# Embedding sums in a DLRM tower: indirect gathers that add in SBUF, in place of a VectorE reduce

### What is the reference?

```python
e = jnp.stack([tbl_0[ids[:, 0]], ..., tbl_38[ids[:, 38]]], axis=1)      # (2048, 39, 64)
f_sigma = jnp.sum(e, axis=1)                                            # (2048, 64)
p = (f_sigma[:, :, None] * f_sigma[:, None, :]).reshape(B, 64 * 64)
z = p @ p_weight                                                        # (2048, 256)
h = jnp.concatenate([z, dense_ctx], axis=1)                             # (2048, 272)
h = jnp.maximum(h @ W_top1 + b_top1, 0.0)                               # 512
h = jnp.maximum(h @ W_top2 + b_top2, 0.0)                               # 256
y = h @ W_top3                                                          # (2048, 1)
```

### Which lines change?

The gathers of a tile write to three places ("lanes") of 64 floats and no longer to 17. The first gather of a lane copies, and each later one adds to what is there; it waits until the gather before it in that place has landed. Gathers of four tiles (at the end of two) are interleaved table by table. VectorE then sums three blocks a tile, for four tiles at a time at two visits, and for two tiles at a time at the end. The ring of six slots goes; every tile has its own place.

```diff
-GATHER_SLOTS = 6
+LANES = 3
+GATHER_GROUPS = ((0, 4), (4, 8), (8, 12), (12, 14), (14, 16))
...
-SUM_VISITS = (7, 12, 17, 21, N_HOT + 2, N_HOT + 5, N_HOT + 8, N_HOT + 10, N_HOT + 14, N_HOT + 17, N_HOT + 20)
+SUM_VISITS = (N_HOT - 1, N_HOT + 10)
...
-        gathered = sb("gathered", [P, GATHER_SLOTS, COLD, EMB], fp32)
+        added = sb("added", [P, TILES, LANES, EMB], fp32)
...
-        tile_landed = [sem(f"tile_landed{i}") for i in range(GATHER_SLOTS)]
-        slot_free = sem("slot_free")
+        rows_landed = [[sem(f"rows_landed{i}_{lane}") for lane in range(LANES)] for i in range(CHUNK_TILES)]
+        lanes_summed = sem("lanes_summed")
...
+        def rows_before(t, g):
+
+            lane = g % LANES
+            return t // CHUNK_TILES * len(range(lane, COLD, LANES)) + g // LANES
...
-            sp.dma_start(index[:, 0, :], ids_tiles[:, 0, :]).then_inc(index_landed[0], 16)
+            sp.dma_start(index[:, 0:CHUNK_TILES, :], ids_tiles[:, 0:CHUNK_TILES, :]).then_inc(index_landed[0], 16)
...
-            for t in range(TILES):
-                if t < 2:
-                    pool.wait_ge(index_landed[t], 16)
-                if t >= GATHER_SLOTS:
-                    pool.wait_ge(slot_free, t - GATHER_SLOTS + 1)
+            for first, end in GATHER_GROUPS:
                 for g, f in enumerate(cold):
-                    nc.gpsimd.indirect_dma_start(
-                        out=gathered[:, t % GATHER_SLOTS, g, :], out_offset=None, in_=tables[f],
-                        in_offset=bass.IndirectOffsetOnAxis(ap=index[:, t, g:g + 1], axis=0),
-                    ).then_inc(tile_landed[t % GATHER_SLOTS], 16)
+                    for t in range(first, end):
+                        if g == 0 and t in (0, CHUNK_TILES):
+                            pool.wait_ge(index_landed[t // CHUNK_TILES], 16)
+                        landed = rows_landed[t % CHUNK_TILES][g % LANES]
+                        if rows_before(t, g):
+                            pool.wait_ge(landed, 16 * rows_before(t, g))
+                        nc.gpsimd.indirect_dma_start(
+                            out=added[:, t, g % LANES, :], out_offset=None, in_=tables[f],
+                            in_offset=bass.IndirectOffsetOnAxis(ap=index[:, t, g:g + 1], axis=0),
+                            compute_op=ALU.add if g >= LANES else ALU.bypass,
+                        ).then_inc(landed, 16)
...
-            def sum_tile(t):
-                slot = t % GATHER_SLOTS
-                dve.wait_ge(tile_landed[slot], (t // GATHER_SLOTS + 1) * 16 * COLD)
-                nc.vector.tensor_reduce(cold_sum[:, t, 0, :], gathered[:, slot, :, :].rearrange("p g e -> p e g"),
-                                        AX.X, ALU.add).then_inc(slot_free, 1)
-                dve.wait_ge(slot_free, t + 1)
+            def sum_lanes(t):
+                for lane in range(LANES):
+                    dve.wait_ge(rows_landed[t % CHUNK_TILES][lane], 16 * rows_before(t + CHUNK_TILES, lane))
+                nc.vector.tensor_reduce(cold_sum[:, t, 0, :], added[:, t, :, :].rearrange("p l e -> p e l"), AX.X, ALU.add)\
+                    .then_inc(lanes_summed, 1)
+                dve.wait_ge(lanes_summed, t + 1)
                 nc.vector.tensor_copy(cold_sum[:, t, 1, :], cold_sum[:, t, 0, :]).then_inc(tile_summed, 1)
...
                 if v in SUM_VISITS:
-                    sum_tile(SUM_VISITS.index(v))
+                    for t in range(CHUNK_TILES):
+                        sum_lanes(SUM_VISITS.index(v) * CHUNK_TILES + t)
...
-            sum_tile(11)
+            for t in range(2 * CHUNK_TILES, 3 * CHUNK_TILES):
+                sum_lanes(t)
...
-                    if c == 2 and k in (10, PAIR_TILES):
-                        sum_tile(12 if k == 10 else 13)
-                    if c == 3 and k in (8, PAIR_TILES):
-                        sum_tile(14 if k == 8 else 15)
+                    if c in (2, 3) and k == PAIR_TILES:
+                        for t in GATHER_GROUPS[c + 1][0], GATHER_GROUPS[c + 1][1] - 1:
+                            sum_lanes(t)
```

More of the change, by code:

```diff
@@ L311, in _ @@
             load_table(2)
-            sp.dma_start(index[:, 1:TILES, :], ids_tiles[:, 1:TILES, :]).then_inc(index_landed[1], 16)
+            sp.dma_start(index[:, CHUNK_TILES:TILES, :], ids_tiles[:, CHUNK_TILES:TILES, :]).then_inc(index_landed[1], 16)
             sp.wait_ge(ids_cast, 1)
```

### Where does the old version spend its time?

How to read it: one execution, slowest core, us unless ns; L and a number is a source line. 1 busy time by engine, 2 the same in 40 slices (tenths; PEclk the granted TensorE clock), 3 DMA queues, 4 the chain that set the end, 5 groups by cost and what they waited for, 6 DMA issues and landing times.

```text
span 437.1 us, 4339 instructions
## 1 busy us (share of the span) xinstructions
PE 383.7 (88%) x1316; PEld 245.9 (56%) x1316; DVE 282.3 (65%) x467; ACT 239.1 (55%) x199; POOL 284.6 (65%) x276
## 2 busy tenths in 40 slices
PE   0788698877878869999999899899999999999798
PEld 0566576655656545656545466575543444487585
DVE  3999989898885768999633475869611562063340
ACT  2399889696986656677755767556331003202102
POOL 5777777887877777777777777777777776000000
PEclk9999989899998889999999999999999999999899
DMA  7679889653453897653439567231177712320520
GB/s 172 155 234 264 245 207 229 172 157 75 132 119 89 198 234 175 155 130 98 119 96 235 112 162 191 59 92 24 26 163 159 180 37 64 95 84 0 145 73 0
DMA packets 40711, 58.55 MB, mean 134 GB/s; under 512 B 11773, under 2 KB 18913, under 8 KB 40624
## 3 DMA queue, kind: packets, MB, share of 16 engines
q1 hardware_dynamic: 31984, 49.35, 42.2%
q0 software_dynamic: 8704, 8.93, 11.0%
HBM read 56.97 MB, written 1.15 MB: 133 GB/s over the span
## 4 chain that ended last, share of the span: by engine, by line
PE 63%; DVE 19%; ACT 7%; DMA 5%; issue 4%; SPq 2%; DVEq 0%; ACTq 0%
PE z_ps L761 24%; PE acc_ps L680 22%; DVE onehot L512 10%; PE h_ps L734 6%; ACT onehot L400 5%; PE z_ps L725 4%; PE h_ps L725 3%; DVE cold_sum L539 3%; DVE codes L522 2%; DMA ids_bc<-ids_rows 2%; DVE halves L502 2%; PE acc_ps L742 1%; DMA s_rows<-s_sb 1%; SPq L283 1%; DVE prod L588 1%
## 5 line engine op out<-in xcount | busy, mean ns | idle before, releaser
L374 POOL DMA_INDIRECT gathered<-in_tbl,index x272 | 284.4, 1045 | 85.0 <-issue 82.6
L680 PE MATMUL acc_ps<-onehot,halves 125*128 125x512 f32 x744 | 197.6, 419 | 45.7 <-DVE onehot L512 27.6
L400 ACT ACTIVATE onehot<-codes 125x2048 fp32r<-125x2048 int16 (+1 forms) x100 | 187.9, 1907 | 62.2 <-PE acc_ps L680 55.7
L680 PEld LDWEIGHTS acc_ps<-onehot,halves 125*128 125x128 f32 x744 | 143.8, 197 | 96.8 <-issue 45.3
L512 DVE TENSOR_SCALAR onehot<-ids_bc,code_sb 125x1024 fp32r<-125x1024 int16 x164 | 113.5, 747 | 18.4 <-PE acc_ps L680 18.0
L761 PE MATMUL z_ps<-prod,wa 128*128 128x512 f32 (+1 forms) x320 | 115.5, 515 | 5.1 <-DVE prod L588 5.1
L588 DVE TENSOR_TENSOR prod<-acc_ps,win 128x512 f32<-128x512 f32 (+1 forms) x85 | 48.0, 580 | 69.5 <-PE z_ps L761 37.5
L761 PEld LDWEIGHTS z_ps<-prod,wa 128*128 128x128 f32 x320 | 61.2, 193 | 51.9 <-issue 43.0
L522 DVE TENSOR_SCALAR codes<-ids_bc,mask_sb 125x1024 int16<-125x1024 int16 x86 | 39.5, 500 | 40.4 <-ACT onehot L400 34.0
L434 ACT ACTIVATE late<-z_ps 128x512 f32<-128x512 f32 (+1 forms) x10 | 4.6, 511 | 59.7 <-PE z_ps L764 59.7
L392 ACT ACTIVATE halves<-stage 125x512 fp32r<-125x512 f32 (+1 forms) x44 | 28.1, 638 | 13.0 <-DMA stage<-in_tbl 13.0
(11 more groups left out here) (37 smaller groups left out, 71.2 us busy)
## 6 DMA issues: line engine op xcount, KB each, us to landing
win<-s_rows SPq DMA_DIRECT2D x48, 256.0 KB, 4.6
ids_bc<-ids_rows SPq DMA_DIRECT2D x43, 256.0 KB, 4.3
stage<-in_tbl SPq DMA_DIRECT2D x44, 240.0 KB
win<-s_rows SPq DMA_DIRECT2D x38, 128.0 KB, 2.8
gathered<-in_tbl,index POOLq DMA_INDIRECT x272, 4.2
wa<-in_pair_a SPq DMA_DIRECT2D x8, 256.0 KB, 4.5
late<-in_pair_b SPq DMA_DIRECT2D x8, 256.0 KB, 5.2
w_sb<-in_W_top SPq DMA_DIRECT2D x2, 512.0 KB
```

The costliest lines, as they stand in the source:

```text
L374: nc.gpsimd.indirect_dma_start(out=gathered[:, t % GATHER_SLOTS, g, :], out_offset=None, in_=tables[f], in_offset=bass.IndirectOffsetOnAxi ...
L400: nc.scalar.activation(onehot[0:ROWS_P, n % SLOTS, :], code.bitcast(u16) if g in (0, 3) else code, ACT.Relu, bias=EXTREME[g], scale=-1.0 i ...
L680: last = nc.tensor.matmul(acc_ps[:, s * PASS_CHUNKS + a, :], halves[0:ROWS_P, v % HALVES, block_row(g, i), :], onehot[0:ROWS_P, n % SLOTS, ...
```

### How long did it take before?

| | us |
|---|---|
| time, median of 3 runs | 437.04 (436.79 to 438.37) |
| the profiled execution's own time | 438.88 |
| its span in the profile | 437.1 |
| TensorE matmul busy | 383.7 (88%) |
| VectorE busy | 282.3 (65%) |
| ScalarE busy | 239.1 (55%) |
| GpSimd busy | 284.6 (65%) |

### Did it help?

Run time went up by 23.9%.

The kernel after the change takes 542.12 us (541.42 to 544.72) against 437.39 us for the kernel before, a ratio of 1.239 (95% interval 1.234 to 1.244): 104.7 us slower. The profiled execution took 542.7 us, its span is 540.9 us.

What follows compares the result with a forecast made beforehand. TensorE was taken to set most of the end, delayed by VectorE's reduces. Six reduces on the chain at 1.7 us gave 10 us, 7 counted, off 437 us: 430 us predicted, range 425 to 450, faster 0.55.

Steps and rivals of the forecast that it cites:

- VectorE's sums become short and save 7 us: VectorE's reduces: 0.4 us instead of 2.06, 27 us less work; six on the chain give 10 us, 7 counted.
- the deduction from 10 to 7 us: On the chain: ScalarE's one-hots or TensorE itself take over some freed time, so 7 of 10 us count.
- The waits for a place are over in time: GpSimd's queue: 12 gathers between (16 us), or 6 in the last two groups (about 7.5 us), cover a 4.2 us landing.
- GpSimd has some 20 us of slack, 75 ns a gather: End of GpSimd's queue: last landing at about 373 us, its sums wanted at about 395 after the saving.
- The issue of an add costs at most little more than that of a copy: GpSimd's queue: 224 gathers become adds, taken to issue at nearly a copy's price; no row prices it.
- The opposite case: GpSimd: 0.2 us more per add, last landing 45 us later, last fold about 420, end 455 us; slower had 0.37.

### Why was the prediction wrong?

The main cause: the issue of a gather that adds holds GpSimd 1.54 us where that of a copy holds it 0.94, and GpSimd's queue had far less slack than that. 224 adds of 272 gathers put 134.4 us on it. With every add made a copy and nothing else changed, the kernel took 427.5 us; with 170 adds in the old kernel, and neither waits for a place nor interleaving, it took 512.9 us.

- *VectorE's sums become short and save 7 us.* The mechanism was right, its size too small. A reduce over 192 elements takes 0.37 us (forecast 0.4). With every gather a copy the kernel was about 12 us faster than before (ratio 0.974, interval 0.967 to 0.982). Counting only the reduces on the chain gives 5 us for the three before the first fold (TensorE's step that takes up the sums), and that fold came 8.7 us earlier; the deduction from 10 to 7 us, for what ScalarE and TensorE would take over, was not borne out. How much of the 12 us is the shorter sums, and how much their new places in VectorE's order, no run separates. With adds, none of this shows, since the sums wait for gathers.
- *The waits for a place are over in time.* Each add waits until the gather before it in its place has landed. Right, but for very little: the time between gathers is 82.6 us in all, as before, and where all gathers were copies, four waits held GpSimd up for 2.3 us in all.
- *GpSimd has some 20 us of slack, 75 ns a gather.* Right. With all gathers copies, the last one was issued at 369.4 us and the last fold began at 390.4. That leaves some 17 us for issue times, since with adds 3.9 us pass from the last issue to the fold. In the kernel before, 33.3 us lay between the two, so against it the slack was 29.5 us: the 12 us that the short sums would have saved were used up as well.
- *The issue of an add costs at most little more than that of a copy.* This is the step that failed. The prediction said itself that no row priced it, and still put the likeliest case at the end of the range where it costs nothing. The opposite case was named with the right mechanism, later landings and a later last fold, but at 0.2 us an add and 455 us. At the measured 0.60 us the same sum comes out: a last landing 134 us after 373, near 507, a last fold some 2 us later and 35 us from there to the end give 544 us, and 542.1 were measured. The range up to 450 us left room for about 0.19 us an add (12.6 us over before and 29.5 of slack, over 224).

The Trainium skill, page "DMA: Bandwidth & Descriptors", section "Anatomy of one DMA — SWDGE (gpsimd) path", calls the time for making descriptors small and variable, and says that many can be made before the cost of one more shows. For the number of rows the runs agree: half of them save a copy 0.04 of 0.94 us and an add 0.13 of 1.54, in quiet stretches. From one kind of operation to the other the step is not small: with the same rows, an add holds GpSimd 0.60 us longer than a copy. Whether that time goes into descriptors no run shows.

What GpSimd does in these 0.60 us stays open. The runs rule out waits, order, VectorE's work beside it and the amount of data (between 128 and 256 bytes a row). A queue that fills up is unlikely, with a median landing of 3.3 us against 4.2 before and the whole price on the first add behind twelve copies. By an estimate from two sizes, some 0.4 us are fixed for each add and 0.2 go with its rows; no run looked inside.

### What carries over to other kernels?

Where an engine's queue runs without a gap, price a new form of its instruction before moving work to it: the slack per instruction (here 75 ns) is the number to hold its price against (here 600 ns), however much another engine is freed (27 us of VectorE's reduces, worth about 12 us of the time, their new places in its order included). An indirect DMA that adds is no free sum: 14 adds a tile cost GpSimd 8.4 us to spare VectorE 1.7. When a wait is labelled "issue" but lasts 40 us, look at what the engine that feeds it was waiting for.

### What did the runs show of the hardware?

- In quiet stretches, issuing an indirect gather of 128 rows of 256 bytes takes GpSimd 0.94 us as a copy and 1.54 us as an add in SBUF, with 0.30 us between two in either case. A wait in between that is already met adds nothing to the 0.30 us.
- Packets: a copy makes 32 (8704 for 272), an add 144 (33792 less 48 copies of 32, for 224), and with half of the rows an add makes 80 (19456 less 1536, for 224) while a copy still makes 32. These counts fit one packet for each row of an add, and 16 more.
- The DMA engines spend more on them, too: 17.3% of 540.9 us against 11.0% of 437.1, which works out to 0.38 us of all 16 engines for an add and 0.18 for a copy. The landings show no delay from it: their median is 3.3 us with adds, 3.6 with every gather a copy, and 4.2 in the kernel before.
- TensorE's granted clock stands at 5 tenths of full speed, the 1.2 GHz level, in the three slices from 230 to 270 us, most of which TensorE spent idle, waiting for the product behind the sums of tiles 4 to 7. It did not lengthen the end, which GpSimd set: from the last fold on it took 34.2 us, and 34.9 before.
